# An attention block between two feed-forward layers on 8 cores: first gate/up blocks in halves, first high parts on ACT, matrices loaded ahead of vectors

### What is the reference?

```python
def ffn(x):                                   # 4 of its weights are shared by both calls
    x = fwht(x * SU_ug) / 64                  # Hadamard transform over 256
    x_up = x @ W_up.T * (Wscale_ug[:1024] * 64)
    x_gate = x @ W_gate.T * (Wscale_ug[1024:] * 64)
    x = silu(x_gate) * x_up
    x = fwht(x * SU_dp) / 64                  # Hadamard transform over 1024
    return x @ W_down.T * (Wscale_dp * 64)

x = resid_pre                                 # (2, 1024, 256) float32
x = x + 0.5 * ffn(layernorm(x))
x = x + attention(layernorm(x))               # 16 heads of 128, causal, ALiBi bias
x = x + 0.5 * ffn(layernorm(x))
```

### Which lines change?

- The first two gate/up blocks both run in halves by token pair, in the order block 0 first pair, had1 of the second pair, block 1 first pair, block 0 second pair, block 1 second pair.
- had1 of the second token pair writes to banks 6 and 7 in place of 1 and 3; the turn of the later tokens, which uses these banks too, waits for its low parts.
- The high parts of the first two gate/up weight loads are made by ACT in place of POOL.
- The matrices are loaded ahead of the vectors on ACT's queue, and DVE's two copies of the Hadamard matrix stand in a step of their own, behind the first normalised rows and ahead of the scaling of the vectors.
- Between the first turn and the first had1, PE multiplies zeros four more times, by 128 columns.
- Some steps near the start have other places in the lists.

```diff
 PE_STEPS = [
-    ("warm_up",), ("ln1_turn", 0), ("had1", 0), ("ln1_turn", 1), ("had1", 1), ("up_gate", 0, 0), ("up_gate", 0, 1),
-    ("up_gate", 1), ("up_gate", 2), ("up_gate", 3), ("up_gate", 4), ("ln1_turn", 2), ("up_gate", 5), ("up_gate", 6),
-    ("had1", 2), ("up_gate", 7), ...
+    ("warm_up", 3, 512), ("ln1_turn", 0), ("warm_up", 4, 128), ("had1", 0), ("ln1_turn", 1), ("up_gate", 0, 0),
+    ("had1", 1), ("up_gate", 1, 0), ("up_gate", 0, 1), ("up_gate", 1, 1), ("up_gate", 2), ("up_gate", 3),
+    ("up_gate", 4), ("ln1_turn", 2), ("up_gate", 5), ("had1", 2), ("up_gate", 6), ("up_gate", 7), ...
 ACT_STEPS = [
-    ("silu_table",), ("ln1_turn", 0), ("had1", 0), ("ln1_turn", 1), ("had1", 1), ("ug_hi", 2), ("silu", 0),
-    ("ug_hi", 3), ("hid_hi", 0), ("silu", 1), ("hid_hi", 1), ("silu", 2), ("ug_hi", 4), ...
+    ("silu_table",), ("ln1_turn", 0), ("ug_hi", 0), ("had1", 0), ("ln1_turn", 1), ("ug_hi", 1), ("had1", 1),
+    ("ug_hi", 2), ("silu", 0), ("ug_hi", 3), ("hid_hi", 0), ("silu", 1), ("silu", 2), ("hid_hi", 1), ("ug_hi", 4), ...
 DVE_STEPS = [
-    ("zeros",), ("ln1_stats", 0), ("consts",), ("ln1_apply", 0), ("ln1_stats", 1), ("ln1_turn", 0), ("ln1_apply", 1),
-    ("had1", 0), ("ln1_turn", 1), ("had1", 1), ("hid", 0), ...
+    ("zeros",), ("ln1_stats", 0), ("ln1_apply", 0), ("had_copy",), ("consts",), ("ln1_stats", 1), ("ln1_turn", 0),
+    ("ln1_apply", 1), ("had1", 0), ("ln1_turn", 1), ("had1", 1), ("hid", 0), ...
 POOL_STEPS = [
-    ("halves",), ("ln1_rstd", 0), ("ln1_rstd", 1), ("ug_hi", 0), ("ug_lo", 0), ("ug_hi", 1), ("ug_lo", 1),
-    ("ug_lo", 2), ...
+    ("halves",), ("ln1_rstd", 0), ("ln1_rstd", 1), ("ug_lo", 0), ("ug_lo", 1), ("ug_lo", 2), ...
...
-        HAD_BANKS = [[bank[0], bank[2]], [bank[1], bank[3]], bank[6:8]]
+        HAD_BANKS = [[bank[0], bank[2]], bank[6:8], bank[6:8]]
...
-            def warm_up():
+            def warm_up(products, cols):
 
                 pe.wait_ge(zeros_set, 1)
                 zeros = own_x[:, :, :].rearrange("p t d -> p (t d)")
-                for _ in range(WARM_UP):
-                    nc.tensor.matmul(bank[0], zeros[:, 0:P], zeros, start=True, stop=True)
+                for _ in range(products):
+                    nc.tensor.matmul(bank[0][:, 0:cols], zeros[:, 0:P], zeros[:, 0:cols], start=True, stop=True)
...
                     if LN1_GROUP[a[0]] > 0:
-                        pe.wait_ge(ffn1.had_ps, DC)
+                        pe.wait_ge(ffn1.had_lo, DC * a[0])
...
-                    if a[0] % JC == 0:
-                        pe.wait_ge(ffn1.had_lo, DC * (1 + a[1] if a[0] == 0 else len(LN1_PARTS)))
+                    if a[0] == JC:
+                        pe.wait_ge(ffn1.had_lo, DC * len(LN1_PARTS))
+                    elif len(a) > 1:
+                        pe.wait_ge(ffn1.had_lo, DC * (1 + a[1]))
...
-            act.dma_start(vec, c_vecs).then_inc(vec_in, 16)
             act.dma_start(mats[:, :], c_mats).then_inc(mats_in, 16)
+            act.dma_start(vec, c_vecs).then_inc(vec_in, 16)
...
+            def had_copy():
                 dve.wait_ge(mats_in, 16)
                 nc.vector.tensor_scalar(had[:, 1, :], raw_had, -1.0, None, ALU.mult)
                 nc.vector.tensor_copy(had[:, 0, :], raw_had).then_inc(had_set, 1)
```

More of the change, by code:

```diff
@@ L44 @@
 DMA_SCRATCH = 4096
-WARM_UP = 3
 EARLY = 4
@@ L72 @@
 PE_STEPS = [
-    ("warm_up",), ("ln1_turn", 0), ("had1", 0), ("ln1_turn", 1), ("had1", 1), ("up_gate", 0, 0), ("up_gate", 0, 1),
-    ("up_gate", 1), ("up_gate", 2), ("up_gate", 3), ("up_gate", 4), ("ln1_turn", 2), ("up_gate", 5), ("up_gate", 6),
-    ("had1", 2), ("up_gate", 7), ("up_gate", 8), ("up_gate", 9), ("up_gate", 10), ("dn_fold", 0), ("dn_fold", 1),
-    ("up_gate", 11), ("dn_fold", 2), ("dn_fold", 3), ("down", 0, None), ("down", 1, None), ("down", 2, None),
-    ("down", 3, None), ("down", 4, None), ("down", 5, None), ("down", 6, None), ("down", 7, None), ("up_gate", 12),
@@ new lines @@
+    ("had1", 1), ("up_gate", 1, 0), ("up_gate", 0, 1), ("up_gate", 1, 1), ("up_gate", 2), ("up_gate", 3),
+    ("up_gate", 4), ("ln1_turn", 2), ("up_gate", 5), ("had1", 2), ("up_gate", 6), ("up_gate", 7), ("up_gate", 8),
+    ("up_gate", 9), ("up_gate", 10), ("dn_fold", 0), ("dn_fold", 1), ("up_gate", 11), ("dn_fold", 2),
+    ("down", 0, None), ("dn_fold", 3), ("down", 1, None), ("down", 2, None), ("down", 3, None), ("down", 4, None),
+    ("down", 5, None), ("down", 6, None), ("down", 7, None), ("up_gate", 12), ("up_gate", 13), ("up_gate", 14),
@@ new lines @@
+    ("down", 8, 0), ("ln2_turn", 0), ("up_gate", 15), ("item", "q", 0, 0, 0), ("item", "q", 0, 1, 0),
+    ("item", "a", 0, 0, 0), ("item", "a", 0, 1, 0), ("down", 9, 0), ("item", "a", 0, 2, 0), ("item", "a", 0, 3, 0),
+    ("down", 10, 0), ("down", 11, 0), ("scores", 0), ("down", 12, 0), ("down", 13, 0), ("down", 14, 0), ("scores", 1),
+    ("scores", 2), ("down", 15, 0), ("turn", 0), ("down", 8, 1), ("scores", 3), ("down", 9, 1), ("down", 10, 1),
+    ("turn", 1), ("down", 11, 1), ("down", 12, 1), ("turn", 2), ("down", 13, 1), ("down", 14, 1), ("turn", 3),
@@ new lines @@
+    ("down", 15, 1), ("ln2_turn", 1), ("mix", 0, 0, 0), ("mix", 0, 0, 1), ("ln2_turn", 2), ("item", "q", 0, 0, 1),
+    ("item", "q", 0, 1, 1), ("item", "a", 0, 0, 1), ("item", "a", 0, 1, 1), ("item", "a", 0, 2, 1),
+    ("item", "a", 0, 3, 1), ("scores", 4), ("item", "q", 1, 2, None), ("scores", 5), ("item", "a", 1, 4, None),
+    ("item", "a", 1, 5, None), ("turn", 4), ("item", "q", 1, 3, None), ("scores", 6), ("item", "a", 1, 6, None),
+    ("item", "a", 1, 7, None), ("scores", 7), ("scores", 8), ("turn", 5), ("item", "q", 2, 4, None), ("turn", 6),
@@ new lines @@
+    ("scores", 9), ("item", "a", 2, 8, None), ("item", "a", 2, 9, None), ("item", "q", 2, 5, None), ("scores", 10),
+    ("turn", 7), ("item", "a", 2, 10, None), ("item", "a", 2, 11, None), ("turn", 8), ("scores", 11), ("turn", 9),
+    ("mix", 0, 1, 0), ("scores", 12), ("mix", 0, 1, 1), ("turn", 10), ("scores", 13), ("item", "z", 0, 0, None),
+    ("turn", 11), ("scores", 14), ("out", 0), ("item", "z", 0, 1, None), ("turn", 12), ("scores", 15), ("out", 1),
+    ("turn", 13), ("scores", 16), ("mix", 1, 0, 0), ("mix", 1, 0, 1), ("item", "q", 3, 6, None), ("turn", 14),
@@ new lines @@
+    ("scores", 17), ("item", "a", 3, 12, None), ("item", "a", 3, 13, None), ("item", "q", 3, 7, None), ("turn", 15),
+    ("scores", 18), ("item", "a", 3, 14, None), ("item", "a", 3, 15, None), ("turn", 16), ("scores", 19),
+    ("mix", 1, 1, 0), ("turn", 17), ("scores", 20), ("mix", 1, 1, 1), ("turn", 18), ("scores", 21),
+    ("item", "z", 1, 2, None), ("turn", 19), ("scores", 22), ("out", 2), ("turn", 20), ("item", "z", 1, 3, None),
+    ("scores", 23), ("out", 3), ("turn", 21), ("mix", 2, 0, 0), ("scores", 24), ("scores", 25), ("turn", 22),
@@ new lines @@
+    ("mix", 2, 0, 1), ("turn", 23), ("scores", 26), ("scores", 27), ("turn", 24), ("mix", 2, 1, 0), ("scores", 28),
+    ("turn", 25), ("mix", 2, 1, 1), ("turn", 26), ("scores", 29), ("item", "z", 2, 4, None), ("turn", 27),
+    ("scores", 30), ("item", "z", 2, 5, None), ("turn", 28), ("scores", 31), ("mix", 3, 0, 0), ("out", 4),
+    ("turn", 29), ("out", 5), ("mix", 3, 0, 1), ("turn", 30), ("turn", 31), ("last_z", 0), ("mix", 3, 1, 0),
+    ("last_out", 0), ("mix", 3, 1, 1), ("ln3_turn", 0), ("last_z", 1), ("had2", 0), ("up_gate2", 0), ("last_out", 1),
[4 rows of a table added]
@@ L120 @@
-    ("ln2_turn", 1), ("item", "q", 0, 0, 1), ("item", "q", 0, 1, 1), ("item", "a", 0, 0, 1), ("item", "a", 0, 1, 1),
-    ("item", "a", 0, 2, 1), ("item", "a", 0, 3, 1), ("weight", "q", 2), ("weight", "k", 2), ("item", "q", 1, 2, None),
-    ("exp", 4), ("weight", "q", 3), ("item", "a", 1, 4, None), ("item", "a", 1, 5, None), ("weight", "k", 3),
+    ("silu_table",), ("ln1_turn", 0), ("ug_hi", 0), ("had1", 0), ("ln1_turn", 1), ("ug_hi", 1), ("had1", 1),
+    ("ug_hi", 2), ("silu", 0), ("ug_hi", 3), ("hid_hi", 0), ("silu", 1), ("silu", 2), ("hid_hi", 1), ("ug_hi", 4),
@@ new lines @@
+    ("hid_hi", 2), ("silu", 3), ("hid_hi", 3), ("silu", 4), ("ln1_turn", 2), ("hid_hi", 4), ("silu", 5),
+    ("hid_hi", 5), ("silu", 6), ("had1", 2), ("hid_hi", 6), ("silu", 7), ("hid_hi", 7), ("silu", 8), ("dn_hi", 0),
+    ("hid_hi", 8), ("silu", 9), ("hid_hi", 9), ("dn_hi", 1), ("silu", 10), ("hid_hi", 10), ("dn_fold", 0),
+    ("dn_fold", 1), ("silu", 11), ("hid_hi", 11), ("dn_fold", 2), ("dn_fold", 3), ("weight", "v", 0),
+    ("weight", "o", 0), ("silu", 12), ("hid_hi", 12), ("silu", 13), ("hid_hi", 13), ("silu", 14), ("hid_hi", 14),
@@ new lines @@
+    ("own_raw", 0), ("ln2_turn", 0), ("silu", 15), ("item", "q", 0, 0, 0), ("hid_hi", 15), ("item", "q", 0, 1, 0),
+    ("item", "a", 0, 0, 0), ("item", "a", 0, 1, 0), ("item", "a", 0, 2, 0), ("item", "a", 0, 3, 0), ("value", 0),
+    ("exp", 0), ("exp", 1), ("turn", 0), ("exp", 2), ("turn", 1), ("exp", 3), ("turn", 2), ("turn", 3),
```

(41 more changed lines are left out.)

### What does the profiler show before the change?

The page is one execution under the profiler, slowest core; times in us unless marked ns, Lnnn a source line. Parts: engine busy times, 40 slices in busy tenths (PEclk is TensorE's granted clock), DMA queues, the critical chain, the costliest instruction groups (busy, mean ns, idle before and its releaser), DMA issues.

```text
span 296.3 us, 4826 instructions; the slowest of 8 cores (291.9 to 296.3 us)
## 1 busy us (share of the span) xinstructions
PE 283.2 (96%) x1774; PEld 254.3 (86%) x1774; DVE 181.7 (61%) x434; ACT 142.1 (48%) x320; POOL 85.8 (29%) x90
## 2 busy tenths in 40 slices
PE   6699999999999998979999999999999999999996
PEld 2498888998899887969889999889998899889895
DVE  2839968724754765787645677557684676423443
ACT  2355446530664344676546557424574254604441
POOL 1538000330004203657244732104646122000000
PEclk9668999999999999988999999999999999999999
DMA  6980000038200002212112310001274002200001
GB/s 156 323 293 8 3 0 0 3 93 337 86 0 2 0 18 68 77 37 72 39 35 72 111 69 0 2 0 38 71 281 147 0 1 63 81 2 0 0 2 35
DMA packets 8390, 19.45 MB, mean 66 GB/s; under 512 B 1072, under 2 KB 1840, under 8 KB 7984
## 3 DMA queue, kind: packets, MB, share of 16 engines
q1 hardware_dynamic: 8080, 19.01, 19.8%
q10 hardware_dynamic: 288, 0.14, 0.3%
HBM read 16.53 MB, written 2.36 MB: 64 GB/s over the span
## 4 chain that ended last, share of the span: by engine, by line
PE 84%; DVE 6%; issue 5%; ACT 2%; DMA 2%; POOLq 0%; POOL 0%; ACTq 0%; DVEq 0%
PE bank L52 24%; PE bank L53 23%; PE bank L54 23%; PE bank L1031 5%; DMA mats<-in_c_mats 2%; PE bank L410 1%; PE bank L1088 1%; PE bank L518 1%; PE bank L1192 1%; DVE p_t L1529 1%; PE bank L1077 1%; PE bank L1043 1%; DVE y L335 1%; PE bank L348 1%; DVE prob L1517 0%
## 5 line engine op out<-in xcount | busy, mean ns | idle before, releaser
L953 POOL TENSOR_TENSOR w_split<-w_raw,w_split 128x512 fp32r<-128x512 f32 x26 | 33.4, 1289 | 36.0 <-ACT w_split L1320 36.0
L959 POOL TENSOR_SCALAR prob<-prob,inv_sum 128x128 f32<-128x128 f32 (+7 forms) x32 | 24.1, 752 | 62.3 <-DVE inv_sum L1627 62.3
L1346 ACT ACTIVATE prob<-prob,minus_max 128x128 f32<-128x128 f32 (+7 forms) x32 | 24.8, 775 | 28.0 <-DVE minus_max L1517 28.0
L52 PE MATMUL bank<-keys,q_abs 128*128 128x512 f32 (+2 forms) x88 | 32.4, 368 | 0.9 <-DVE q_abs L1491 0.9
L54 PE MATMUL bank<-keys,q_abs 128*128 128x512 f32 (+2 forms) x88 | 30.8, 350 | 0.0
L1529 DVE TENSOR_TENSOR p_t<-bank,p_t 128x384 fp32r<-128x384 f32 (+3 forms) x48 | 24.0, 530 | 11.0 <-ACT p_t L1361 10.8
L53 PE MATMUL bank<-keys,q_abs 128*128 128x512 f32 (+2 forms) x88 | 30.7, 349 | 0.0
L52 PE MATMUL bank<-p_t,value 128*128 128x512 f32 (+2 forms) x80 | 29.7, 371 | 0.4 <-DVE p_t L1529 0.4
L1513 DVE TENSOR_SCALAR bank<-bank 128x512 f32<-128x512 f32 (+3 forms) x48 | 26.9, 560 | 3.9 <-PE bank L54 2.7
L54 PE MATMUL bank<-p_t,value 128*128 128x512 f32 (+2 forms) x80 | 28.9, 361 | 0.0
L53 PE MATMUL bank<-p_t,value 128*128 128x512 f32 (+2 forms) x80 | 28.8, 360 | 0.0
(11 more groups left out here) (186 smaller groups left out, 739.0 us busy)
## 6 DMA issues: line engine op xcount, KB each, us to landing
w_raw<-in_wo SPq DMA_DIRECT2D x8, 256.0 KB, 2.8
w_dn_spill<-q_abs SPq DMA_DIRECT2D x1, 2048.0 KB, 11.0
q_abs<-w_dn_spill SPq DMA_DIRECT2D x1, 2048.0 KB, 8.7
raw_ug<-in_ug SPq DMA_DIRECT2D x3, 512.0 KB, 10.5
w_raw<-in_wv SPq DMA_DIRECT2D x6, 256.0 KB, 2.8
w_raw<-in_wq SPq DMA_DIRECT2D x6, 256.0 KB, 2.6
w_raw<-in_wk SPq DMA_DIRECT2D x6, 256.0 KB, 2.7
raw_dn<-in_dn SPq DMA_DIRECT2D x1, 1024.0 KB, 14.0
```

The source lines that it names most:

```text
L52: nc.tensor.matmul(out, lhs[HI], rhs[HI], start=start, stop=False, **kw)
L953: nc.gpsimd.tensor_tensor(split(*a, LO), w_raw[:, n % RAW, :], split(*a, HI).bitcast(F32), ALU.subtract).then_inc(w_lo, 1)
L959: nc.gpsimd.tensor_scalar(row, row, inv_sum[:, u % KT:u % KT + 1], 1.0, ALU.mult, ALU.mult)\
L1346: nc.scalar.activation(row, row, ACT.Exp, scale=-1.0, bias=minus_max[:, g:g + 1], accum_out=row_sum[:, g:g + 1]).then_inc(exp_done, 1)
```

### How fast was the old version?

| | us |
|---|---|
| median of 3 runs | 297.81 (297.78 to 298.7) |
| the profiled execution: its own time | 298.15 |
| the profiled execution: span of its slowest core, core 5 | 296.3 |
| PE busy on core 5 | 283.2 (96%) |
| DVE busy on core 5 | 181.7 (61%) |
| ACT busy on core 5 | 142.1 (48%) |
| POOL busy on core 5 | 85.8 (29%) |

### What was expected?

The prediction took a chain into the first matrix products, then PE from 14.07 us, to bound the kernel: 297.81 - 1.3 (earlier continuous work) - 2.2 (clock) = 294.3 us, between 292.3 and 297.0.

### Faster or slower?

Faster: a run takes 0.5% less time than it did.

| | before | after |
|---|---|---|
| median, us | 297.81 (9 runs) | 296.60 (9 runs) |
| ratio of after to before | | 0.995, 95% interval 0.9936 to 0.9964 |
| the profiled execution: its own time, us | 298.15 | 296.04 |
| its slowest core, us | 296.3 (core 5) | 294.2 (core 7) |
| its fastest core, us | 291.9 (core 1) | 292.3 (core 6) |

A forecast was written before the change was run, and what follows sets the result against it.

The forecast's parts named there:

- The clock drop will vanish on most cores: Near the start: an earlier first turn and extra zeros on PE end the early half-clock stretch on most cores.
- The slowest core gains 2.2 us from the clock: Core 5, at half clock until nearly 20 us, gains some 2.2 us, not the full 4.4 us to core 1.
- The first turn comes 1.3 us sooner: PE's first turn, at 8.39 us on core 5, comes 1.3 us earlier with rows first and matrices loaded first.
- What PE gains at the start reaches the end: From 14.07 us PE bounds the kernel and hardly pauses, so continuous work beginning about 1.3 us sooner should shorten the whole.
- The strongest way to end slower: Late vectors delay signs, ACT waits for weight loads, PE stalls before block 1 at half clock: 299.3 us; slower, chance 0.05.

### Why was the prediction wrong?

The forecast was 294.3 us, between 292.3 and 297.0; the time is 296.6 us. A gain of 3.5 us was forecast and 1.2 us came, a third of it. The direction was right, and so was the clock as the larger term of the sum (2.2 us). The other term failed: 1.3 us on every core from work that starts sooner.

**The main cause.** The gain is TensorE's clock, and the rest of the change gives part of it back. Before, PE waited ahead of its first turn on the cores where the matrices came late (1.8 to 2.4 us on cores 0, 3, 5 and 6), and these four then ran 10.2 us at 0.50 of the clock. The change fills PE's waits, and no core falls near the start any more. Zeros in PE's waits, with nothing else changed, gave a ratio of 0.9949 (0.9928 to 0.9969) to the kernel before, so the clock alone gives as much as the whole change did at first (0.995). The whole change beside it on the same chip gave 0.9994 (0.9968 to 1.0021). What takes it back near the start is DVE: the stretch from the first Hadamard product to DVE's low part of the third hidden block took 17.1 us before on cores 1 and 2, which kept the clock, and takes 18.1 to 18.2 us after on all eight. Core 1 keeps its clock near the start in both kernels and ends 1.6 us later (291.9 and 293.5 us).

**"The clock drop will vanish on most cores": right.** Near the start it vanished on all eight. Two parts of the change were taken out one at a time, and each was needed on some cores. Without the zeros behind the first turn, five cores fell for 3.4 us at 8.8 to 10.0 us. With the second pair's Hadamard product (had1) put back ahead of block 0's first half, three cores fell for 3.4 us at 13.5 to 14.0 us, behind waits of PE of 0.8 and 0.9 us. With only the early part of the change on the kernel before, three cores fell for 3.4 to 6.8 us. The Trainium skill, page "TensorE: Matmul & The Clock Gate", section "What's actually happening", says that the engine's default is half rate and that activity releases it. On core 5 before, the rows agree: 0.50 behind the waits, and 1.00 again from 20 to 24 us, after PE had been busy without a pause from 18 us on.

**"The slowest core gains 2.2 us from the clock": about right for that core, wrong for the time.** The 4.4 us between core 5 and core 1 were read as what could be won, and a share of it was taken. The drop had cost 2.0 to 2.8 us on the four cores that had it in full, by the stretch named above (19.1 to 19.9 us in place of 17.1 us). On core 5 the account is: the first Hadamard product 0.8 us sooner, 2.8 us from the clock, 1.1 us given back; its low part comes 2.5 us sooner and its span is 2.6 us shorter. But the metric is the slowest of eight. Core 1, which had lost no clock near the start, got 1.6 us longer, and core 7, which had lost 3.4 us there, got 1.9 us longer. And the slowest core is now one that loses clock later, which the change does not touch: in the seven runs of 296.99 us or less it had a span of 294.0 to 295.1 us at a mean clock of 0.981 to 0.985, where the cores at 0.987 or more average 292.9 us. In the profiled execution that core, 7, has a half-clock stretch of 3.4 us at 130 us and two stretches of about 4 us at 0.8125 near 70 and 126 us. The forecast had allowed for a drop on one core, but had not asked what the change costs a core that already kept its clock.

**"The first turn comes 1.3 us sooner": mis-sized, and not on every core.** It came 1.04 us sooner on core 5, up to 1.5 us on core 6, not at all on core 4, and 0.1 to 0.5 us later on cores 1, 2 and 7, where DVE had waited 0, 0.94 and 1.13 us for the matrices, less than core 5's 2.07 us. DVE no longer waits for them anywhere, and the turn starts 3.02 to 3.05 us after the first rows' statistics on all cores. But these statistics start later: at 4.47 in place of 4.01 us on core 1, and averaged over the cores, at 3.95 to 4.19 us in the six profiled executions with the matrices loaded first, in place of 3.80 and 3.82 us in the two with the vectors first. So the order of these loads most likely delays the rows, though it was not changed alone. The scaled signs came later too (7.54 in place of 5.16 us on core 1), since the vectors now stand behind the matrices and the copies.

**"What PE gains at the start reaches the end": the step that failed.** It rested on PE hardly pausing from 14 us on. PE did begin its unbroken work sooner on all eight cores, by 0.2 to 2.2 us and 1.1 us on average (from the second had1 before, from the first gate/up product after). It did not reach the end because PE had been busy with DVE only just ahead of it: on core 1 before, DVE's low part of the third hidden block ended at 26.55 us, and PE, done with the product before at 26.59 us, took the bank that it frees at 26.61 us. After, that low part starts 1.77 us later, and PE waits for it on all eight cores, for 1.2 to 1.3 us. On core 1 DVE has no pause from 20.36 us to the end of that low part, and 2.80 us of it go to two tiles that take 0.72 us when POOL is quiet: POOL's 2.4 us subtraction runs beside them. With only that subtraction moved later (by moving the high part that releases it), PE's wait was gone, the low part came 2.1 us sooner behind the first had1, and the cores that keep the clock averaged 291.5 us in place of 292.9 us. The overlap itself is not new: before, the subtraction ran beside the four tiles as well and they took 3.09 us, so moving it is a gain that the kernel before had open too, not tried there. The Trainium skill, page "GPSIMD Engine Reference", section "Key points", says that GpSimd shares its SBUF interfaces with VectorE and contends with instructions in a 2-port mode or with two SBUF inputs. The 2.80 in place of 0.72 us agrees that the two contend; no run shows which of the two conditions it is.

**Where core 1's 1.77 us come from**, by its traces of the two kernels: 0.71 us from the later first had1 (0.47 us from the turn, 0.24 us because DVE's copies, scaling and second statistics now stand ahead of its signed low part); 0.63 us more until the first hidden product, as block 1's first half now runs ahead of block 0's second; 0.31 us back until the second hidden product; and 0.74 us from there to the low part. DVE does the same work without a pause in that last stretch in both kernels, but more slowly: the variance step takes 0.91 in place of 0.63 us, and the tiles 2.80 and 0.72 us in place of 3.09 us for all four, as DVE now starts them when POOL starts its subtraction and not 0.4 us into it. That POOL is the reason is shown for the tiles: the same DVE order took 5.2 us for this stretch with the last subtraction out of the way, 7.3 us with it. What the new order costs by itself is not shown. With had1 back ahead of block 0 the first hidden product came 0.74 us sooner behind the first had1, but the low part only 0.15 us (core 2 there, core 1 here), since DVE then waited 0.39 and 0.35 us for ACT.

**"The strongest way to end slower": its pieces were partly there.** The vectors do hold up the signs, and a wait of PE did open, but behind block 3, not ahead of block 1, and at full clock or at 0.81, not at half.

What stays open: why the gain was 0.5% in the first measurement and nothing on the other chip. There one die shows stretches at 0.8125 of the clock all through the kernel and sets the slowest core. The change's median was 1.6 us above that of zeros alone, but on cores at the same mean clock, 0.987 or more, the difference was 0.4 us. The rest goes with that die's mean clock, 0.965 with the change and 0.972 with zeros alone, and whether the change or the chip brought that is not shown. No trace of the kernel before was taken there.

### What carries over to other kernels?

Read the clock of every core, not of the slowest alone: where a few short waits of TensorE cost some cores their clock, filling these waits with small products of zeros may bring the whole gain, as it did here, and it is a small change that should be tried alone first. "PE is busy 100%" does not say that PE sets the time: before moving its work forward, see how far the engine that frees its banks is ahead, and what that engine shares with a third. And a term read from the slowest core must be checked against the fastest one, since that is where the metric goes next.

### What did the runs show of the hardware?

- Waits of TensorE of 0.8 to 0.9 us near 11 and 12.5 us, behind earlier ones, were followed by 3.4 us at half clock on three cores of eight, while the others with the same waits kept it. The same list of steps falls on one core and not on its neighbour, so each core's clock has to be read.
- A clock of 0.8125 comes to the four cores of a die, or to two of them, together: its first stretch begins 18 to 26 us into the kernel in every profiled execution, within 1 us on such cores, has the same length on them (15.2 us on cores 0 to 3 after, 6.9 us on cores 4 and 5, 8.1 us on cores 6 and 7), and ends while PE stays fully busy (on core 1 after, PEclk is 0.81 from 24 to 28 us and 0.98 over 32 to 60 us with PE busy for all 28.00 us). The Trainium skill, page "TensorE: Matmul & The Clock Gate", section "Seeing it yourself", describes a limiter that takes a die to 13/16 when three cores run dense products and holds it while the load lasts. The level agrees with the trace, the holding does not: here it lets go under load, and the measurement decides.
- Two DVE operations on normalised rows took 2.80 us together beside POOL's subtraction and 0.72 us without it.
- A half-clock stretch of 3.4 us put off DVE's low part by about 0.4 us where PE still had waits in it (at 9 to 13 us), and by about 1.6 us where PE's work was unbroken (at 14 to 17 us).
